# Other counts of dummy products on TensorE in the last feed-forward of an audio tower

## The edit

Six counts of dummy products are changed: 14 and 22 ahead of the up projection become 4 and 13, and three times 36, 8 and 28 beside the range of gelu's results and its quantisation become three times 16, 2 and 13. The waits between them stay.

```diff
             pe.wait_ge(w_q_set, 2)
             pe.wait_ge(x_range, 3)
-            keep_warm(pe, 14, 0)
+            keep_warm(pe, 4, 0)
             pe.wait_ge(x_all, 1)
-            keep_warm(pe, 22, 0)
+            keep_warm(pe, 13, 0)
             for m in range(HM):
                 for c in range(NC):
                     if m == 0:
...
             pe.wait_ge(hid1_set, HM)
             for n in range(2, 5):
                 pe.wait_ge(hid_range, 2 * n)
-                keep_warm(pe, 36, 0)
+                keep_warm(pe, 16, 0)
             pe.wait_ge(hid_range, 10)
-            keep_warm(pe, 8, 0)
+            keep_warm(pe, 2, 0)
             pe.wait_ge(hid_all, 1)
-            keep_warm(pe, 28, 0)
+            keep_warm(pe, 13, 0)
             for c in range(NC):
                 for k in range(0, HM, 2):
                     pe.wait_ge(hid_q_set, c * HM // 2 + k // 2 + 1)
```

## The program it belongs to

```python
def _affine_quantize(x):
    amin, amax = (jnp.min(x), jnp.max(x))
    scale = jnp.maximum((amax - amin) / 255.0, 1e-08)
    zp = jnp.clip(jnp.round(-amin / scale) + QMIN, QMIN, QMAX)
    q = jnp.clip(jnp.round(x / scale) + zp, QMIN, QMAX)
    return (q, scale, zp)
...
def _qlinear(x, W, b):
    xq, sx, zx = _affine_quantize(x)
    wq, sw = _sym_quantize(W)
    acc = jnp.einsum('bsh,oh->bso', xq - zx, wq)
    return acc * (sx * sw) + b
h = _qlinear(x, W1, b1)            # 256 -> 1024, the up projection
h = jax.nn.gelu(h, approximate=False)
out = _qlinear(h, W2, b2)          # 1024 -> 256, the down projection
...
h = h + _L1_ffn_ref(_layernorm(h, axis=-1), L1_ffn_W1, L1_ffn_b1, L1_ffn_W2, L1_ffn_b2)
```

## Baseline

| what | value |
|---|---|
| time, median of 3 runs | 659.72 us |
| the profiled execution's own time | 660.11 us |
| its span in the trace | 658.3 us |
| mean granted clock of TensorE | 0.961 of full speed |
| TensorE, matmul (PE) | busy 606.2 us, 92% |
| VectorE (DVE) | busy 323.6 us, 49% |
| ScalarE (ACT) | busy 229.8 us, 35% |
| GpSimd (POOL) | busy 98.8 us, 15% |
| dummy products, line 279, whole kernel | 678 records, 92.0 us, 300 ns each |
| share of the chain that ended last, line 279 | 10% |
| gelu, line 1060, 8 blocks | 607.38 to 615.83 us |
| range of gelu's results, lines 1497 and 1498 | 608.56 to 625.25 us |

### Its profile

One profiled execution on the slowest core, in us unless ns is written; L12 is line 12 of the kernel. 1 busy time (PEld: TensorE's weight loads), 2 busy tenths in 40 slices (PEclk: granted clock), 3 DMA queues, 4 the chain that ended last, 5 costly groups with the idle time before them and its releaser, 6 DMA issues.

```text
span 658.3 us, 14171 instructions
## 1 busy us (share of the span) xinstructions
PE 606.2 (92%) x5722; PEld 403.2 (61%) x5723; DVE 323.6 (49%) x520; ACT 229.8 (35%) x360; POOL 98.8 (15%) x79
## 2 busy tenths in 40 slices
PE   9998999999999988799999999999999944898897
PEld 6765565665656644786555555554577544767695
DVE  1346444564445642553344433444255899644950
ACT  0233333334343332402333433334303624543440
POOL 0011111111111110002211222212210044230001
PEclk9999999999999998978999999999979985898999
DMA  9013225132250300023001000001080000000001
GB/s 345 26 35 135 96 89 183 32 152 89 94 183 32 151 16 14 6 55 97 25 24 32 32 32 28 26 26 32 20 259 3 1 1 1 1 2 1 0 2 60
DMA packets 11454, 40.15 MB, mean 61 GB/s; under 512 B 2074, under 2 KB 5842, under 8 KB 10146
## 3 DMA queue, kind: packets, MB, share of 16 engines
q1 hardware_dynamic: 9602, 34.76, 15.1%
q0 software_dynamic: 1824, 4.98, 2.4%
HBM read 35.28 MB, written 4.46 MB: 60 GB/s over the span
## 4 chain that ended last, share of the span: by engine, by line
PE 50%; issue 33%; DVE 7%; POOL 3%; DMA 3%; ACT 3%; SPq 0%; POOLq 0%; DVEq 0%; ACTq 0%
PE ps L612 12%; PE ps L279 10%; PE ps L647 7%; POOL arena L1540 3%; PE ps L631 2%; PE ps L718 2%; PE ps L429 2%; DVE experts L1353 1%; PE ps L263 1%; PE ps L271 1%; DMA arena<-ys 1%; PE ps L520 1%; ACT experts L1060 1%; PE ps L766 1%; DMA arena<-hs,row_in 1%
## 5 line engine op out<-in xcount | busy, mean ns | idle before, releaser
L612 PE MATMUL ps<-experts,arena 128*64 x304 | 97.0, 462 | 1.2 <-ACT arena L937 1.2
L279 PE MATMUL ps<-mean_w 128*128 128x128 f32 x678 | 92.0, 300 | 5.9 <-ACT experts L1060 2.9
L279 PEld LDWEIGHTS ps<-mean_w 128*128 128x128 f32 x678 | 88.9, 215 | 9.1 <-issue 5.0
L616 PE MATMUL ps<-arena 128*64 128x352 f32 x288 | 91.9, 462 | 0.0
L454 PE MATMUL ps<-hn,arena 128*128 128x480 f32 x192 | 83.8, 579 | 3.6 <-ACT arena L864 1.0
L612 PEld LDWEIGHTS ps<-experts,arena 128*64 128x64 f32 x304 | 40.0, 137 | 42.1 <-issue 24.5
L1108 DVE TENSOR_TENSOR arena<-ps,arena 128x480 f32<-128x480 f32 x32 | 19.6, 653 | 88.0 <-PE ps L468 88.0
L454 PEld LDWEIGHTS ps<-hn,arena 128*128 128x128 f32 x192 | 34.4, 189 | 42.5 <-issue 32.9
L520 PE MATMUL ps<-arena 128*128 128x480 f32 x128 | 57.5, 593 | 1.4 <-ACT arena L898 1.1
L1540 POOL TENSOR_TENSOR arena<-arena,stat 128x960 f32<-128x960 f32 x16 | 28.8, 1799 | 186.5 <-DVE stat L1121 186.5
L647 PE MATMUL ps<-experts,arena 128*64 x228 | 53.1, 383 | 3.5 <-issue 2.3
(11 more groups left out here) (210 smaller groups left out, 931.4 us busy)
## 6 DMA issues: line engine op xcount, KB each, us to landing
experts<-experts_dram SPq DMA_DIRECT2D x8, 2176.0 KB, 9.0
arena<-w_qkv_dram SPq DMA_DIRECT2D x8, 512.0 KB, 3.6
arena<-w_out_dram SPq DMA_DIRECT2D x8, 256.0 KB, 2.6
arena<-ys SPq DMA_DIRECT2D x4, 480.0 KB, 6.9
experts<-w_up_dram SPq DMA_DIRECT2D x1, 1024.0 KB, 11.1
experts<-w_down_dram SPq DMA_DIRECT2D x1, 1024.0 KB, 14.3
arena<-x_patches_dram SPq DMA_DIRECT2D x2, 480.0 KB, 4.6
arena<-x_patches_dram SPq DMA_DIRECT2D x1, 960.0 KB, 7.2
```

Source lines behind the costliest of these rows:

```text
L279: pe.matmul(bank(b, P), mean_w[:, :], mean_w[:, :], start=True, stop=True)
L612: mm = pe.matmul(ps[0:HALF, j, 0:FH], x_T[:, b, k, 0:HALF], experts[:, e, k * 2 * F + j * FH:k * 2 * F + (j + 1) * FH], start=(k == 0), st ...
L616: mm = pe.matmul(ps[HALF:P, j, 0:FH], x_T[:, b, k, HALF:P], up_b[:, k, j * FH:(j + 1) * FH], start=(k == 0), stop=(k == DK - 1))
```

## Timing with the edit

The kernel now needs 3.1% less time.

With the new counts the kernel takes 639.86 us, the median of four runs (638.99 to 640.38), against 660.19 us for the kernel before on the same chip (four runs, 658.14 to 661.31): 20.3 us less, a ratio of 0.9694 with a 95% interval of 0.9667 to 0.9721. The forecast was 638.5 us, between 636.3 and 642.5.

The account below looks back on a forecast made before the run. The prediction took surplus dummy products in TensorE's queue to bound the last feed-forward's end. Gains of 3.9 us ahead of the up projection and 17.3 us to the down projection's end made 659.7 - 21.2 = 638.5 us, range 636.3 to 642.5.

Parts of the forecast that it names:

- What bounds this part: Last feed-forward: dummies queued on TensorE ahead of real products hold up the end, and a surplus is paid in full.
- The term for the down projection: From the dummies beside the range to the down projection's end: it ends near 637.5 instead of 654.78, 17.3 us sooner.
- The stores behind it: After the down projection: the stores keep their length, so the 17.3 us gained before them reaches the end.
- The term for the up projection: Ahead of the up projection: with 4 and 13 dummies and the same slow stretch, it starts about 3.9 us earlier.
- The clock as the way to a slower kernel: Both dummy stretches and down projection: fewer dummies leave TensorE at half clock, about 663 us; chance of slower 0.01.

## Looking back

### Why the prediction was right, and where its terms were off

**What bounds this part.** The prediction said that dummy products queued on TensorE ahead of real ones are paid in full once they run past the moment when the real operands are ready. That held, and it is the main cause of the measured 20.3 us (660.19 to 639.86 us, ratio 0.9694, interval 0.9667 to 0.9721). Before, 144 dummies beside the range of gelu's results ended 18 us after the first quantised pair of blocks, and with these counts alone cut to 63 the kernel took 641.29 us against 658.68 us, 17.4 us less. In that run's trace the way from the first gelu to the end of the down projection shrank from 47.40 to 30.32 us.

**The term for the down projection.** Forecast: the dummies end about when the first pair is ready, VectorE paces the projection at 1.01 us a pair, and it ends 30.1 us after the first gelu, 17.3 us sooner. Measured: 30.32 us with the range counts alone changed, and 30.95 us with the whole change, where about 3.4 us of the dummies had half clock. The forecast had called such a stretch mostly caught up; 1.5 us of delay in the dummies (15.96 against 14.49 us) became 0.63 us at the end of the projection, and nothing at the end of the kernel.

**The stores behind it, a step that missed.** The prediction said that they keep their length. With the dummies beside the range cut alone, the way from the end of the down projection to the end of the span grew from 3.52 to 4.36 us; with the whole change it was 3.76 us. The result's first half is added on GpSimd while VectorE still quantises, and that addition took 2.06 and 1.81 us against 1.20 us before; the stores queue behind it. In both cases it is 34.7 us from the first gelu to the end of the span, against 50.9 us before: 16.2 us less, where 17.3 were forecast.

**The term for the up projection, the step that missed most.** The prediction took the half-clock stretch of the trace before, some 3.5 us, over into the changed kernel and so forecast 3.9 us. In the profiled execution after the change the half clock lasted nearly 7 us, and the term was 1.95 us: 8.80 us from the first dummy to the first gelu against 10.75. With these two counts alone changed the trace showed one stretch of 3.5 us and 3.95 us of gain, while the median of ten runs was 2.2 us less (656.47 against 658.68 us, interval 0.4 to 3.6 us). In a third trace with the same 4 and 13 dummies there, from the kernel without any dummy beside the range, the gain was 3.24 us. So the term can come out as forecast, but the clock takes up to 2 us of it back, and in the profiled execution after the change it did.

**Why the total came out close all the same.** Partly by luck. In the two traces the way from the first of these dummies to the end of the span is 18.2 us shorter, where 21.2 us were forecast. The profiled execution after the change also reached this stretch 2.1 us sooner, and nothing ahead of it had been changed; over six traces that start lies between 593.05 and 596.90 us. The cause of that stays open: scatter can explain it, but the two traces with all 144 dummies beside the range have the latest starts. One execution's trace is therefore no measure of the last 2 us of this gain; the two parts measured alone, 2.2 and 17.4 us, give 19.6.

**The clock as the way to a slower kernel.** The prediction named a half clock all the way through both stretches as the strongest way to lose, at about 663 us. By its own terms that is 659.7 + 2.6 us (63 x 0.45 + 13.3 us in place of 32.42 + 6.64) + 4 us ahead, about 666 us. The half clock did not last so long: the down projection ran at full clock after the change. Even with no dummy at all beside the range, where TensorE stood idle for some 17 us and the first 6 us of the down projection had half clock, the kernel took 638.59 us (ratio 0.969, interval 0.9642 to 0.9738), since VectorE's pace hides most of it. The projection ended 1.8 us later behind its last pair than at full clock, and the span 0.9 us later.

### What to carry to other kernels

Dummy products in an in-order queue should end no later than the operands of the next real product are there: compare the end of their run with the end of the last instruction that makes those operands, and count every product beyond it, 0.225 us here, as lost, as long as nothing else sets the end. 81 dummies fewer gave 16.2 us in the traces; but once other engines set the end, dummies that ran 1.5 us longer did not move it. A busy share of 92% hides such a surplus; the chain does not, but one has to see that its longest piece writes what nobody reads. Before keeping the rest, time the kernel without them: where another engine paces the real products, half clock costs little (here 1.8 us at the end of the projection, 0.9 us at the end of the kernel), and the dummies may buy nothing that can be measured.

### What the runs showed of the hardware that was not expected

The same instructions ahead of the up projection met different clocks. With 4 and 13 dummies the half clock lasted nearly 7 us in one execution and some 3.5 us in two others, and the time from the first dummy to the first gelu was 8.80, 6.80 and 7.51 us. Beside the range, TensorE paused 2.87 or 2.88 us behind the up projection in five traces; in four of them the dummies behind the pause ran at full clock (63 of them in 14.49 us in two of these), in one, the kernel after the change, they had half clock for about 3.4 us and took 15.96 us. The Trainium skill, in "TensorE: Matmul & The Clock Gate", section "What's actually happening", says that the window in which the gate looks at the engine's activity runs freely and isn't reset when a kernel starts, so that the point of transition varies. By that rule equal code may get unequal clocks, and these traces agree. What no run here settles is which position of the pause makes one stretch into two.
